# Dense products of a block in four parts between four gathered groups, in a graph layer

### Which function is being tuned?

```python
xn = _layernorm(x, axis=-1)
support = xn @ W_neighbor
gathered = support[edge_src] * edge_weight[:, None]
act_neighbor = jax.ops.segment_sum(gathered, edge_dst, num_segments=N_NODES)
```

### Which lines change?

On TensorE the 49 products stand in four parts (13, 12, 12 and 12), one behind each group of the block's last round, and `applied` and `add_dots` come behind the last of them. On VectorE the wait for `applied` and the addition of `whole` stand behind the fourth selection and the addition of the bias. GpSimd's, ScalarE's and SyncE's programs are the same.

```diff
-        halves = [range(0, 25), range(25, TILES)]
+        quarters = [range(0, 13), range(13, 25), range(25, 37), range(37, TILES)]
...
                     select_node(*groups[1])
                     select_node(*groups[2])
+                    select_node(*groups[3])
+                    add_bias(b, groups[3][3])
                     dve.wait_ge(applied, b + 2)
                     nc.vector.tensor_tensor(acc[:, b, :], acc[:, b, :], whole, ALU.add).then_inc(apply_added, 1)
-                    select_node(*groups[3])
-                    add_bias(b, groups[3][3])
                     dve.wait_ge(v2, b + (step.n + 1))
...
-                    for hi in halves[0]:
+                    for hi in quarters[0]:
                         apply(b, hi)
                     sum_group(*groups[1])
-                    for hi in halves[1]:
+                    for hi in quarters[1]:
+                        apply(b, hi)
+                    sum_group(*groups[2])
+                    for hi in quarters[2]:
+                        apply(b, hi)
+                    sum_group(*groups[3])
+                    for hi in quarters[3]:
                         apply(b, hi)
                     pe.wait_ge(sup_used, b * TILES + TILES + STREAM)
                     pe.sem_inc(applied, 1)
-                    sum_group(*groups[2])
                     add_dots(b * KV_BLOCK + TURNS)
-                    sum_group(*groups[3])
```

### Where does the old version spend its time?

How to read it: one execution, slowest core, us unless ns; L and a number is a source line. 1 busy time by engine, 2 the same in 40 slices (tenths; PEclk the granted TensorE clock), 3 DMA queues, 4 the chain that set the end, 5 groups by cost and what they waited for, 6 DMA issues and landing times. The chain is left out here.

```text
span 2517.0 us, 52313 instructions
## 1 busy us (share of the span) xinstructions
PE 2213.3 (88%) x11706; PEld 1781.9 (71%) x11707; DVE 1358.7 (54%) x3506; ACT 822.5 (33%) x2530; POOL 1489.5 (59%) x1636
## 2 busy tenths in 40 slices
PE   5589888898888998898898876948999999999997
PEld 4456666566665766676576655837999999999997
DVE  6877777466664875586487353766222222222221
ACT  2254444123442343143144000224333333333332
POOL 3277777767775777677777774011555544554553
PEclk8899999998999999998999997959999999999999
DMA  7433334633345335434634642870222222222222
GB/s 264 154 103 101 101 108 122 182 105 106 107 122 168 103 112 157 141 113 122 193 111 125 190 146 71 291 279 11 36 35 38 35 35 38 35 35 38 36 34 32
DMA packets 160179, 272.96 MB, mean 108 GB/s; under 512 B 29901, under 2 KB 115661, under 8 KB 159789
## 3 DMA queue, kind: packets, MB, share of 16 engines
q0 software_dynamic: 78480, 195.05, 29.3%
q1 hardware_dynamic: 81632, 77.16, 9.5%
HBM read 232.65 MB, written 39.45 MB: 108 GB/s over the span
## 5 line engine op out<-in xcount | busy, mean ns | idle before, releaser
L755 POOL DMA_INDIRECT big<-support_d,big x1088 | 1055.3, 970 | 367.7 <-issue 295.4
L1036 PE MATMUL psBB<-big 128*128 128x256 f32 x2176 | 542.0, 404 | 102.0 <-DMA big<-support_d,big 58.0
L1036 PEld LDWEIGHTS psBB<-big 128*128 128x128 f32 x2176 | 431.7, 202 | 207.9 <-issue 143.6
L931 DVE TENSOR_SCALAR R_<-big 128x196 f32 x768 | 337.6, 469 | 178.8 <-PE psD L1050 94.1
L1518 POOL DMA_INDIRECT out<-accs,sidx x104 | 234.3, 2253 | 295.8 <-DVE accs L1592 275.2
L914 DVE TENSOR_SCALAR big<-big 128x128 f32 x1088 | 308.3, 367 | 127.7 <-PE psBB L1036 107.0
L1050 PE MATMUL psD<-R_,xn 128*128 128x196 f32 x840 | 193.2, 356 | 12.0 <-DVE R_ L931 11.4
L1624 PE MATMUL psBB<-accs 128*128 128x128 f32 x1664 | 196.9, 277 | 0.0
L1624 PE MATMUL psC<-accs 128*128 128x128 f32 x1664 | 194.3, 275 | 0.0
L1624 PEld LDWEIGHTS psBB<-accs 128*128 128x128 f32 x1664 | 192.6, 194 | 0.0
L1624 PEld LDWEIGHTS psC<-accs 128*128 128x128 f32 x1664 | 190.0, 192 | 0.1
(11 more groups left out here) (284 smaller groups left out, 2596.1 us busy)
## 6 DMA issues: line engine op xcount, KB each, us to landing
big<-support_d SPq DMA_DIRECT2D x140, 128.0 KB, 3.6
big<-support_d,big POOLq DMA_INDIRECT x1088
big<-w POOLq DMA_DIRECT2D x16, 1024.0 KB, 11.8
sup_s_<-support_d SPq DMA_DIRECT2D x105, 128.0 KB
big<-xnT_d SPq DMA_DIRECT2D x98, 128.0 KB, 3.5
out<-accs SPq DMA_DIRECT2D x7, 896.0 KB, 11.0
accs<-x POOLq DMA_DIRECT2D x5, 896.0 KB, 9.2
xnT_d<-xT SPq DMA_DIRECT2D x25, 128.0 KB, 1.8
```

The lines of the kernel that those rows point to most:

```text
L755: nc.gpsimd.indirect_dma_start(out=G[:, s, t, :], out_offset=None, in_=support_d, in_offset=bass.IndirectOffsetOnAxis(ap=idxs[:, s * GT + ...
L931: nc.vector.tensor_scalar(R[:, s * UNROLL + t, :].rearrange("p (h d) -> p h d", d=WIDE), places, key[:, c], wts[:, c], ALU.is_equal, ALU.m ...
L1036: nc.tensor.matmul(psBB[:, bank, 0:D], S[:, t, :], G[:, s, t, :], start=(t == 0), stop=(t == GT - 1)).then_inc(s_used[t], 1)
```

### How fast was the old version?

| | us |
|---|---|
| median of three runs | 2530.0 |
| the profiled execution, its own time | 2518.71 |
| its span | 2517.0 |
| of it, first to last gather | 109.6 to 1546.7 |
| busy TensorE, VectorE, ScalarE, GpSimd | 2213.3, 1358.7, 822.5, 1489.5 |

### Faster or slower?

Change in run time: -1.0%.

| | before | with the change |
|---|---|---|
| median, us | 2529.5 (2527.5 to 2533.0, 4 runs) | 2502.8 (2500.8 to 2506.0, 4 runs) |
| ratio to the kernel before, 95% interval | | 0.990 (0.9878 to 0.9921) |
| span of the profiled execution | 2517.0 | 2499.0 |
| GpSimd's idle time released by line 1040 | 46.3 | 23.1 |
| start of the last group's mark | 1556.6 | 1534.1 |

It is 26.7 us faster by the medians; forecast were 18.4 us, 2511.6 us, and a range from 2502 to 2525 that just holds the 2502.8.

A forecast was written before the change was run, and what follows sets the result against it. GpSimd's issue of gathers was taken to set the stage's pace, with its waits for buffers to be won: 6.1 + 10.8 + 1.5 = 18.4 us, from the median 2530.0 to 2511.6 us; range 2502 to 2525 us.

The forecast's parts named there:

- Block 0, 6.1 us: End of block 0: buffers come free before GpSimd needs them, so its wait before group 9.2 goes; gain 6.1 us.
- Block 1, 10.8 us: End of block 1: of 19 us of GpSimd's waits 2.1 stay and 5.5 return before group 17.0; gain 10.8 us.
- TensorE is 6.1 us earlier there too: Before block 1 ends: TensorE, waiting for gathers anyway, was taken to be 6.1 us earlier, as GpSimd is from block 0.
- Block 2, 1.5 us: End of block 2: group 22.0 waits for group 21.0's mark, so this block adds only 1.5 us of gain.
- VectorE's chain: Behind `applied` at block 2's end: 6.7 us to TensorE's next group 0, of which TensorE waits 1.6 us.
- Blocks 3 and 4, nothing: Ends of blocks 3 and 4: no gain, since GpSimd hardly waited there.
- the gathers stretched by the bias: GpSimd's group during the bias's addition: one gather of 3.05 us, the group 12.3 us, kept the same in both kernels.
- The frame: The sum: 18.4 us taken from the profiled execution's 2518.7 us, then carried to the runs' median of 2530.0 us.
- (a): Rival, stream loads: the ring does not refill in a group's time, parts take 9.3 us; 2521.8 us, chance 0.14.
- (b): Rival, TensorE at the blocks' ends: it loses its clock at the seams, running at 1.2 GHz; 2560 us, chance 0.05.
- (c): Rival, group 0 of the next round: GpSimd's waits come back whole through VectorE's longer chain; 2529.6 us, chance 0.04.
- The slow end of 8.3 us for all parts: Parts of products: loads slowed wherever gathers no longer pause, all parts 8.3 us in place of 7.6; gain 14.2 us.

The follow-up runs named there:

- e6_later_add_kv: Changed kernel with VectorE's addition of the products a block later and TensorE's keys and values behind each turn's first group: 2625.6 us, ratio 1.0392.
- e10_change_again: The changed kernel, unedited, profiled a second time: 2505.2 us, ratio 0.9911 to the kernel before.
- e1_before_again: The kernel before, unedited, profiled a second time: 2531.6 us, ratio 1.0001.
- e4_half_columns: Changed kernel with loads, products and their addition on 128 columns, half of each streamed tile: ratio 0.9849 to the kernel before.
- e5_later_add: Changed kernel with VectorE's wait for the block's products and the addition of `whole` moved on by a block: 2503.4 us, ratio 0.9883.

### Why was the prediction right, and where it fell short?

The mechanism held in every step that a run could test. The shortest test needs all traces at once: from the start of GpSimd's first gather to that of its last, less what its waits for marks cost beyond the usual 0.30 us, it is 1395.5 us in the first profile of the kernel before, 1397.5 in the first of the change, and 1392 to 1398 in eleven of the twelve profiles (1406 in e6_later_add_kv). These waits fell by 23.5 us between those two profiles and the whole by 21.5.

GpSimd's pace sets the stage; the gain is its waits for buffers; they vanish at block 0, and come back in part at group 0 of the next round. The sign, the places of the waits and the size within a third were right. The gain was underrated: 18.4 us against 26.7 by the medians, whose ratio leaves 20 to 31 us, against 22.5 us (16 to 29) in e10_change_again, and against 25.2 us by the last marks of two profiles of each kernel (1556.6 and 1564.0; 1534.1 and 1536.1). Some of this is chance: ahead of the first block's end, where no instruction was changed, GpSimd was already 2.6 and 3.0 us earlier in the profiles of the change. The range holds 2502.8 by 0.8 us only. The term that was too small is block 1, and beside it the frame of the sum.

By its own steps, from the first profiles of both:

- **Block 0, 6.1 us.** GpSimd was 2.6 us earlier ahead of the change and 8.0 us earlier at group 15.0, ahead of block 1's products: 5.4 us from the change. But the term is a reading of one execution. The wait that it removes was 6.38 us there and 9.97 in e1_before_again, so 6.1 was the low end of it; between e1_before_again and e10_change_again the term is 9.7 us.
- **Block 1, 10.8 us.** Group 17.0 went out at 818.40 in place of 841.3, 22.9 us earlier, so 14.9 us came from this block (14.2 between e1_before_again and e10_change_again). Of the 4.1 us more, 1.2 are shorter parts: the way from mark 0 to the next round's mark 0 took 49.9 us (767.5 to 817.4), not 51.1. The other 2.9 us are in "TensorE is 6.1 us earlier there too": it came to this block's end 10.9 us earlier and GpSimd 8.0. I had taken the two to move alike, since both hang on the gathers. But in rounds 13 and 14 two groups took 5.4 us in place of 3.7 in the profile before, and one did with the change. This group is one of the two (the kernel before, then the change):

```profile
680.80 5.41 PE L1036 MATMUL psBB<-big 128*128 128x256 f32 x16 [1.24 <-DVE big L914]
```

```profile
672.46 3.73 PE L1036 MATMUL psBB<-big 128*128 128x256 f32 x16 [1.24 <-DVE big L914]
```

  In the slow one the granted clock was 0.56 in its first half and 0.81 in its second. In e1_before_again the same group took 3.73 us. So up to 1.7 of these 2.9 us are the state of the clock in one execution rather than the change.
- **Block 2, 1.5 us.** 22.0 went out 24.4 us earlier, 1.5 more than 17.0. The parts of the sum were less exact than the sum: VectorE's chain cost 2.1 us, not 1.6, and the group behind it 1.7 us more, at a granted 0.73 and 0.62 in its two halves, which was not in the sum; e10_change_again had no such group, and a wait 3.2 us shorter.
- **Blocks 3 and 4, nothing.** Right, or a little less than nothing: GpSimd was 24.4 us earlier at 22.0 and 22.6 at the last gather. Of these 1.8 us the gathers stretched by the bias, which I had held equal, explain 0.5 (2.42 and 3.00 us against 2.46 and 2.45); the rest was not traced.
- **The frame.** Terms read from one profile carried its luck. Its execution took 2518.7 us where the median was 2530, and it had the least waiting of the three profiles with old marks (46.3 against 51.2 and 54.7 us). A gain that consists of removed waits is underrated from an execution with few of them. I had noted the 11 us and drew nothing from it.

The rivals: (a), parts of 9.3 us, is excluded by the windows, the longest of which is 7.9 us. (b), the clock at the seams, does not come at the seams (all windows of parts at 1.00) but does at one group behind VectorE's wait; e4_half_columns shows that it needs only less work between the same waits. Waits of 1.24, 2.11 and 3.08 us stood before groups that ran partly at the lower clock, while 1.24, 1.79 and 2.44 us stood before groups at the full one, so the wait just before a group does not decide it. The Trainium skill, "TensorE: Matmul & The Clock Gate", section "Why this matters for your kernels", asks for no idle gap of over about 3 us between bursts of matmuls. That is too lenient here, where the lower clock came behind gaps of 1.24 and 2.11 us, and the trace decides. (c) is excluded, and e5_later_add shows why: VectorE's chain is worth under 3 us. The slow end of 8.3 us for all parts did not come: they took 7.4 us with gathers running throughout, and 5.4 with the ring of 11, so sharing the DMA engines with the gathers did not set their length here. The Trainium skill, "DMA: Bandwidth & Descriptors", section "Queues, rings and completion order", says that a DMA engine takes turns between the queues that have work; no run here shows such a turn by itself.

### What carries over to other kernels?

Where one engine issues at a fixed pace into a ring of buffers, look for its waits where another engine does a long piece of work between two releases, and cut or shorten that piece; size the gain from more than one execution, since it consists of waits. Before a piece of work is moved, ask what it covers where it stands: 3.6 us of keys and values looked like delay at a block's end, and moving them cost 122 us, most likely since they covered VectorE's way in every turn.

### What did the runs show of the hardware?

- TensorE's clock can fall to its lower level (1.2 GHz) behind short waits, and not always: groups of 8 took 5.41 us after 1.24 or 2.11 us of waiting, 6.21 after 3.08, and 3.73 after 1.24, 1.79 or 2.44 us. Halving the work between waits (e4_half_columns) brought the granted clock down to 0.81 in a part, and the groups took 4.6 to 5.7 us in place of 3.6.
- Tiles of half the bytes take a part from 7.4 to 6.4 us only, at a granted clock of 0.81 to 0.96; four buffers more take it to 5.4 at 1.00. How early a load is asked for, against the 3.6 us that it takes to land, counted for more than its size.
- The addition of the bias, on VectorE, stretches a gather that GpSimd issues at the same time, from 0.95 us to 3.05 us and here to 3.55 us (VectorE's addition, then the gather):

```profile
492.87 2.82 DVE L943 TENSOR_TENSOR accs<-accs,bias 128x2560 f32<-128x2560 f32 x1
492.98 3.55 POOL L755 DMA_INDIRECT big<-support_d,big  x1 [0.30 <-issue]
```
